# Reordering work between TensorE, VectorE and ScalarE in the quantising stage of a routed two-layer kernel

## The diff under test

Five edits. ScalarE runs one tiny activation as soon as the identity is there. The magnitudes of pair 1, like those of pair 0, are made by VectorE. In pair 1 TensorE does gating(0), turn_q(1) and gating(1) around the first half of product 1, and ScalarE takes its evictions in other places: adapter_high after group 3's scaling in place of group 2's, logits(0) one group later, and so on. Of product 9 six chunks and its short part for the centroids run with pair 6, and two are held. VectorE works out the tables of the tiles before it waits for the placed tokens, and the first token tile is lowered one chunk earlier.

```diff
--- before.py
+++ after.py
@@ -386,8 +386,8 @@
             for p in range(NP):
                 if p + 2 < NP:
                     sp.wait_ge(steps_ready, G * (p + 1))
-                    if p == 0:
-                        sp.wait_ge(first_abs, 1)
+                    if p < 2:
+                        sp.wait_ge(first_abs, p + 1)
                     load_x(p + 2)
                 if p == 2:
 
@@ -397,7 +397,10 @@
                     sp.wait_ge(prod, KC + 1)
                     sp.dma_start(stage[:, 1, :], lora_a.rearrange("a r i -> (a r) i")).then_inc(lora_a_in, 16)
                     for c in range(KC):
-                        sp.wait_ge(raw0_free, c + 1)
+                        if c < KC - 1:
+                            sp.wait_ge(raw0_free, c + 1)
+                        else:
+                            sp.wait_ge(prod, KC + 2)
                         if c >= 4:
                             sp.wait_ge(zero_in[c % 4], 16)
                         sp.dma_start(raw0[:, c, :], ew_v[c]).then_inc(zero_in[c % 4], 16)
@@ -617,6 +620,9 @@
             wide = lambda a: a.rearrange("p b h -> p (b h)")
             spread = lambda a: a.rearrange("p (k c) -> p k c", k=KC)
 
+            act.wait_ge(iota_done, 2)
+            nc.scalar.activation(smx[:, 3, 0:1], ident[:, 0:1], ACT.Copy)
+
             def centroid_columns():
                 act.wait_ge(setup_T, 1)
                 nc.scalar.copy(w2c[:, :, :], spread(main[:, 0, 0:KC * CL])).then_inc(setup_out, 1)
@@ -661,8 +667,20 @@
                     elif g >= 2:
                         w2_rows(g - 2)
                     return
-                if p == 1 and g < 2:
-                    w2_rows(G - 2 + g)
+                if p == 1:
+                    if g < 2:
+                        w2_rows(G - 2 + g)
+                    elif g == 2:
+                        take(0)
+                    elif g == 4:
+                        adapter_high()
+                    elif g == 5:
+                        logits(0)
+                    elif g == 6:
+                        take(1)
+                    elif g == G:
+                        logits(1)
+                    return
                 if g == 2:
                     take(2 * p - 2)
                 elif g == 4:
@@ -672,9 +690,7 @@
                 elif g == 7:
                     logits(2 * p - 1)
                 if g == 3:
-                    if p == 1:
-                        adapter_high()
-                    elif p in MERGED_EARLY:
+                    if p in MERGED_EARLY:
                         merged(MERGED_EARLY[p])
                 elif g == 6 and p == NP - 1:
                     adapter_factor()
@@ -708,9 +724,8 @@
                         act.wait_ge(picked, G * (p - 1) + g + 1)
                         quotient(p, g)
                     if g == 0:
-                        if p == 1:
-                            act.wait_ge(setup_T, KC + 1)
-                        nc.scalar.activation(wide(magnitude[p % 2]), wide(xa[:, p % 2, :, :]), ACT.Abs)
+                        if p >= 2:
+                            nc.scalar.activation(wide(magnitude[p % 2]), wide(xa[:, p % 2, :, :]), ACT.Abs)
                     else:
                         scale(p, g - 1)
                     other(p, g)
@@ -891,7 +906,7 @@
 
                 if (p, g) == (0, 7):
                     constants()
-                elif (p, g) == (1, 3):
+                elif (p, g) == (1, 5):
                     adapter_low()
                 elif (p, g) == (1, 7):
                     biases()
@@ -926,18 +941,22 @@
                             last = V.copy_predicated(row, wide(mask[:, g % 4, :, :]), wide(bucket[g]))
                     last.then_inc(picked, 1)
 
-                if p == 0:
-                    dve.wait_ge(x_first, 32)
-                    V.tensor_scalar(wide(magnitude[0]).bitcast(I32), wide(xa[:, 0, :, :]).bitcast(I32), 0x7fffffff, None,
+                if p < 2:
+                    if p == 0:
+                        dve.wait_ge(x_first, 32)
+                    else:
+                        dve.wait_ge(x_in[1], 16)
+                        dve.wait_ge(setup_T, KC + 1)
+                    V.tensor_scalar(wide(magnitude[p]).bitcast(I32), wide(xa[:, p, :, :]).bitcast(I32), 0x7fffffff, None,
                                     ALU.bitwise_and).then_inc(first_abs, 1)
-                    dve.wait_ge(first_abs, 1)
+                    dve.wait_ge(first_abs, p + 1)
                     above(1)
                 clip(0)
                 for g in range(G):
                     ahead = g + 2 if p == 0 else g + 1
                     if p == 0 and g >= 1:
                         clip(g)
-                    if ahead < G:
+                    if ahead < G and (p, ahead) != (1, 1):
                         above(ahead)
                     if p >= 1 and g + 1 < G:
                         clip(g + 1)
@@ -1021,8 +1040,6 @@
             chain(V.tensor_tensor(mt_cmp[:, :, :], mt_row[:, :].unsqueeze(2).broadcast_to((P, MT, E - 1)),
                                   ends[:, 0:E - 1].unsqueeze(1).broadcast_to((P, MT, E - 1)), ALU.is_ge))
             chain(V.tensor_reduce(mt_exp[:, :], mt_cmp[:, :, :], axis=AX.X, op=ALU.add))
-            dve.wait_ge(placed, 1)
-            V.tensor_copy(toku[:, :], psg[:, 0:MT]).then_inc(routed, 1)
             V.tensor_scalar(mt_need[:, :], mt_exp[:, :], float(KC), 2.0, ALU.mult, ALU.add)
             V.tensor_copy(used[:, :], ends[:, E - 1:E])
             V.tensor_scalar(fills[:, :], ends[:, E - 2:E - 1], float(PARTS), 1.0, ALU.mult, ALU.add)
@@ -1034,6 +1051,8 @@
             chain(V.tensor_copy(mt_exp[:, :], mt_int[:, :]))
             chain(V.tensor_scalar(mt_par[:, :], mt_exp[:, :], float(SLOT1), None, ALU.mult))
             V.tensor_copy(slotu[:, :, :], slots[:, :, :]).then_inc(tables, 1)
+            dve.wait_ge(placed, 1)
+            V.tensor_copy(toku[:, :], psg[:, 0:MT]).then_inc(routed, 1)
 
             V.tensor_scalar(stored[:, 0:1], used[:, :], 1.0, None, ALU.add)
             chain(V.tensor_copy(stored[:, 1:2], used[:, :]))
@@ -1066,7 +1085,7 @@
             for c in range(KC):
                 dve.wait_ge(zero_hi, c + 1)
                 lower(0, c, raw0[:, c, :])
-                if c == KC // 2:
+                if c == KC // 2 - 1:
                     lower_first(0)
             for c in range(KC):
                 dve.wait_ge(zero_hi, KC + c + 1)
@@ -1288,16 +1307,19 @@
                 for k in range(first, end):
                     for o, source in ((main[:, b, 0:NB], raw0[:, k, 0:NB]), (main[:, b, NB:H], raw0[:, k, NB:H])):
                         last = mm(o, stationary(m, k), source, k == 0, k == KC - 1)
-                    if m == KC + 1:
+                    if m == KC + 1 and k < KC - 1:
                         last.then_inc(raw0_free, 1)
-                if end == KC:
+                if m == KC + 1 and end == KC:
+                    last.then_inc(prod, 1)
+                elif end == KC or (m == KC + 1 and end == KC - 2):
                     if m in (1, 2):
                         pe.wait_ge(prod_lo, m)
                     elif m >= 3:
                         pe.wait_ge(prod_out, m - 2)
                     for k in range(KC):
                         last = mm(psg[:, b * CL:(b + 1) * CL], stationary(m, k), w2c[:, k, :], k == 0, k == KC - 1)
-                    last.then_inc(prod, 1)
+                    if m <= KC:
+                        last.then_inc(prod, 1)
 
             def adapter_scores():
                 for k in range(KC):
@@ -1332,21 +1354,25 @@
             pe.wait_ge(setup_out, KC + 1)
             adapter_product(NB, H)
             adapter_scores()
-            for p in range(NP - 1):
+            pe.wait_ge(const_in, 16 * N_CONST)
+            gating(0)
+            turn_q(1)
+            product(1, 0, KC // 2)
+            gating(1)
+            product(1, KC // 2)
+            for p in range(1, NP - 1):
                 m = PRODUCTS[p]
-                if p >= 1:
-                    turn_q(2 * p)
+                turn_q(2 * p)
                 product(m, 0, KC // 2)
                 gating(2 * p)
                 turn_q(2 * p + 1)
-                if p < NP - 2:
-                    product(m, KC // 2)
+                product(m, KC // 2, KC if p < NP - 2 else KC - 2)
                 gating(2 * p + 1)
                 if p in (2, 4):
                     product(m + 1)
             turn_lora()
             pe.wait_ge(picked, G * NP - 2)
-            product(KC + 1, KC // 2)
+            product(KC + 1, KC - 2)
             turn_q(NT - 2)
             turn_q(NT - 1)
             gating(NT - 2)
```

## The program it belongs to

```python
gi = jnp.sum(jnp.abs(x)[..., None] <= thresholds, axis=-1)          # 8 thresholds
idx = jnp.minimum(gi, G - 1)
d = deltas[idx]; zp = zero_points[idx]
x_quant = jnp.clip(jnp.round(x / d) + zp, 0, N_LEVELS - 1)
q = jnp.where(gi == G, 0.0, (x_quant - zp) * d)
logits = jnp.einsum('bsh,he->bse', q, gate_w)
topv, topi = jax.lax.top_k(logits, 2)
w_e = onehot(topi) weighted by softmax(topv)
x = x + jnp.einsum('bsh,eho,bse->bso', q, expert_w, w_e)
base = jnp.einsum('bsi,oi->bso', x, w1) + b1 + scale * lora_delta   # first linear of layer 1
dense = base @ w2.T + b2                                            # second linear of layer 1
out = x + where(query_sel & row_sel, dense, 0)                      # selection by centroids
```

## Where the time went without the edit

| what | us |
|---|---|
| median of 3 runs | 1059.28 |
| the profiled execution's own time | 1059.1 |
| its span | 1057.3 |
| TensorE matmul busy | 901.8 (85%) |
| VectorE busy | 590.9 (56%) |
| ScalarE busy | 470.1 (44%) |
| VectorE busy in 60 to 80 us, of 20 | 14.49 |
| VectorE busy in 180 to 200 us, of 20 | 20.00 |
| one magnitude pass over a pair, by ScalarE / by VectorE | 1.92 / 1.23 |
| last selection of pair 1 ends, with its biases | 104.16 |

### One profiled run, no edit

How to read it: one execution, slowest core, us unless ns; L and a number is a source line. 1 busy time by engine, 2 the same in 40 slices (tenths; PEclk the granted TensorE clock), 3 DMA queues, 4 the chain that set the end, 5 groups by cost and what they waited for, 6 DMA issues and landing times.

```text
span 1057.3 us, 13183 instructions
## 1 busy us (share of the span) xinstructions
PE 901.8 (85%) x4141; PEld 694.7 (66%) x4142; DVE 590.9 (56%) x581; ACT 470.1 (44%) x427; POOL 216.1 (20%) x196
## 2 busy tenths in 40 slices
PE   2684769579477299999999999999993999999997
PEld 2443435345344287888888888888882788887885
DVE  7969999999996899594000003300005344555543
ACT  6979989989983612222232222222224222112220
POOL 3000101001000143354223322332211211222200
PEclk8686879879766589999999999999996999999999
DMA  8413343213044649775222223522227344444410
GB/s 236 133 51 133 122 148 139 83 62 141 21 161 178 241 156 319 259 261 217 99 90 88 79 99 127 178 79 100 80 80 268 120 147 167 167 167 166 151 65 40
DMA packets 50504, 148.43 MB, mean 140 GB/s; under 512 B 15600, under 2 KB 15600, under 8 KB 50288
## 3 DMA queue, kind: packets, MB, share of 16 engines
q1 hardware_dynamic: 32480, 82.73, 22.6%
q0 software_dynamic: 12384, 45.98, 12.6%
q10 hardware_dynamic: 5616, 19.41, 4.6%
HBM read 106.32 MB, written 45.45 MB: 144 GB/s over the span
## 4 chain that ended last, share of the span: by engine, by line
PE 70%; DVE 16%; ACT 6%; issue 4%; DMA 2%; DVEq 0%; ACTq 0%; POOL 0%; POOLq 0%
PE main L1228 60%; DVE qrow L926 7%; PE psg L1228 3%; DVE buckets L907 3%; PE pst L1370 3%; PE psl L1228 2%; ACT buckets L690 2%; ACT buckets L685 2%; PE pst L1424 1%; DVE wslots L1084 1%; DVE mask L902 1%; DMA par<-n_L_cond_scaling_factors 1%; DVE qrow L917 1%; ACT raw L630 1%; PE pst L1319 1%
## 5 line engine op out<-in xcount | busy, mean ns | idle before, releaser
L1228 PE MATMUL main<-wslots,split 128*128 (+1 forms) x2496 | 589.0, 394 | 3.4 <-DVE wslots L1049 2.2
L1228 PEld LDWEIGHTS main<-wslots,split 128*128 128x128 f32 x2496 | 466.2, 189 | 102.9 <-issue 7.6
L762 ACT COPY yout<-main 128x1024 f32<-128x1024 f32 x36 | 36.5, 1013 | 300.0 <-PE main L1228 300.0
L1228 PE MATMUL main<-raw,stage 128*128 128x512 f32 x288 | 139.7, 643 | 11.6 <-DVE qrow L926 8.6
L1084 DVE CAST wslots<-stage 128x1024 fp32r<-128x1024 f32 x48 | 42.7, 890 | 176.3 <-PE main L1228 174.5
L565 POOL TENSOR_TENSOR split<-gring,split 128x1024 fp32r<-128x1024 f32 x34 | 83.6, 2460 | 247.5 <-ACT gring L756 247.5
L1228 PEld LDWEIGHTS main<-raw,stage 128*128 128x128 f32 x288 | 58.9, 210 | 81.7 <-issue 69.4
L926 DVE COPY_PREDICATED qrow<-mask,buckets 128x2048 f32<-128x2048 uint8 x39 | 97.2, 2492 | 0.7
L1095 DVE TENSOR_TENSOR wslots<-wslots 128x1088 fp32r<-128x1088 f32 x8 | 9.9, 1296 | 133.6 <-ACT wslots L828 133.6
L685 ACT ACTIVATE buckets<-xa,par 128x2048 int32<-128x2048 f32 x40 | 80.4, 2011 | 0.0
L690 ACT ACTIVATE buckets<-buckets,par 128x2048 f32<-128x2048 int32 x40 | 79.8, 2005 | 0.0
(11 more groups left out here) (206 smaller groups left out, 931.3 us busy)
## 6 DMA issues: line engine op xcount, KB each, us to landing
stage<-in_L_ffn_expert_w SPq DMA_DIRECT2D x48, 512.0 KB, 5.3
y_dram<-yout ACTq DMA_DIRECT2D x36, 512.0 KB, 2.6
q_dram<-qrow SPq DMA_DIRECT2D x8, 1024.0 KB, 4.6
raw<-in_L_ffn_expert_w SPq DMA_DIRECT2D x16, 512.0 KB, 5.3
stage<-in_x SPq DMA_DIRECT2D x16, 512.0 KB, 5.1
out<-yout SPq DMA_DIRECT2D x16, 512.0 KB, 2.6
xa<-in_x SPq DMA_DIRECT2D x7, 1024.0 KB, 6.4
m_dram<-mev POOLq DMA_DIRECT2D x8, 544.0 KB, 3.0
```

What stands on the lines that cost most here:

```text
L762: nc.scalar.copy(yout[:, b, :], main[:, b, :]).then_inc(y_out, 1)
L1228: return nc.tensor.matmul(o, l, r, start=start, stop=stop)
```

## Measured

Faster: a run takes 1.4% less time than it did.

The kernel after takes 1045.31 us (median of 4 runs, 1044.23 to 1045.79) against 1059.54 us before in the same comparison: the ratio is 0.9859, 95% interval 0.9847 to 0.9871, 14.2 us less. The forecast was 1047.3 us, 1043.5 to 1052.

What follows compares the result with a forecast made beforehand. VectorE was taken to set the pace until about 330 us, with TensorE's long matmul stage behind it; 1.3 + 8.0 + 1.2 + 2.0 + 0.3 = 12.8 us gave 1046.5, eased to 1047.3 us, 8 in 10 between 1043.5 and 1052.

Steps and rivals of the forecast that it cites:

- The table load: Start: the 1.28 us load between the parameters and the first quotient moves into the wait for the parameters; gain 1.3 us.
- The last pair: Pair 7: VectorE's 1.26 us wait, from ScalarE waiting for the turned adapter, which comes about 1.5 us sooner; gain 1.2 us.
- The tail: After the last picks: fewer held matmuls free tile 14's turn at once, but turns and gatings run cold; net gain 2 us.
- The tables: Tile tables ahead of the token wait fill an idle stretch, but the gathers start hardly sooner; gain 0.3 us.
- such waits: Waits that take the place of those removed: a little put back, moving the forecast from 1046.5 to 1047.3 us.
- main term: Pair 1: VectorE's 11.2 us of waits for scaled buckets, less 1.2 of magnitudes and 2.0 of remaining wait; gain 8.0 us.
- The far case: Lowering against gathers, TensorE cold through tail and first tiles, product 1 late: 13 us back, about 1061 us; slower 0.02.

## Looking back

### Why the prediction was right, and where two of its steps missed

**The main cause.** The kernel is 14.2 us faster, about half of it because VectorE no longer waits for ScalarE in the second pair of tiles. VectorE sets the pace until about 330 us and was idle for 11.2 us in that pair, in four waits; one of 2.1 us is left, the 2.0 us that the forecast had kept. With that pair alone put back as it was, the kernel took 1052.7 us against 1045.3 us. The forecast had 8.0 us for this; the lead over the kernel before grew by 8.1 us between the first quotient and the third pair, and putting the pair back cost 7.3 us in the trace and 7.4 us by the medians. The other 0.8 us are not the work of this edit: with the pair back as it was, its third wait was still 2.6 in place of 3.4 us, behind a product of TensorE that took 9.25 us there and 10.08 us in the kernel before. That waits taken from a stage bound by one engine arrive whole at its end was right: the pair put back cost 7.3 us at its own end and 7.5 us at the end of the stage.

**Which part of it.** The forecast blamed both ScalarE's magnitude pass and evictions asked for too soon. Both are real and the second is the larger: with the magnitudes alone back on ScalarE the third pair began 1.9 us later, of the 7.3 us for the whole. The other 5.4 us are the order: TensorE's and the places of the evictions together, which no run took apart.

**The table load.** Forecast 1.3 us, measured 1.34: the first quotient starts at 9.41 in place of 10.75 us, and the 1.28 us load lies at 2.14 us, inside the wait for the parameters, and VectorE's wait for that first bucket fell from 2.59 to 1.31 us. No run put this edit back alone; its size is read from the two traces. The Trainium skill, "ScalarE: Activation LUTs", section "What ACT_TABLE_LOAD costs", gives about 1283 ns for the load itself; both traces agree, 1.28 us.

**The last pair.** Forecast 1.2 us for a 1.26 us wait that would go, as two more chunks of the last product (the ninth) ahead of the adapter's transposes would keep TensorE at its higher clock. It went in that way: the gating ahead of the transposes took 1.90 us in place of 3.58 and the transposes 1.07 in place of 1.95, and with four chunks held again both slow times and a wait of 1.30 us came back. The lead grew by 1.4 us where the wait had been and by 1.5 us in all between the third pair and the last pick; another wait, of 0.55 us at 262 us, went as well.

**The tail, mis-sized.** The forecast took 2.0 us from holding two chunks of the last product in place of four, as it charged the turns (transposes of q) and gatings of the last two tiles for a cold TensorE. The lead grew by 5.0 us from the last pick to the turn of tile 14, the last but one (11.02 to 16.04 us). The two held chunks took 5.52 us where four had taken 9.58, the turns ran at 1.09 us and the first gating at 1.95 us; only the last took 3.55 us, as it had before. So the penalty that the forecast subtracted was not there with two held. The forecast also counted its held matmuls wrongly, four in place of the eight that stand against the sixteen in the trace; that did no harm, as the eight ended 0.66 us before the rows were picked. With no chunk held the turns did cost 0.8 to 0.9 us more each, but the gatings took 1.99 and 2.32 us and the tail was 7.1 us long against 7.0. That these agree is partly chance, as the last gating took anything from 2.18 to 3.55 us in kernels that hold two chunks. What makes two held chunks better than none is mostly upstream: with all eight ahead of the adapter's transposes ScalarE waited 3.5 us for these and VectorE 3.0 us, and the kernel took 1049.9 us. With four held it took 1048.9 us, its profiled execution 1052.5 us. By the trace the edit is worth 6.3 us with its part in pair 7, by the medians 3.6 us; that size stays open.

**The tables, and the price that was not in the sum.** The forecast gave 0.3 us to the tables and left the tile stage out. The tables brought nothing that the traces show: from the last gating's end to the copy of the placed tokens it is 16.3 us with them first and 16.4 us with them behind. What came with them cost more: VectorE's lowering then ran beside GpSimd's gathers, which took 2.0 us each in place of 1.0, the first gathered rows were turned 6.5 in place of 5.5 us behind the copy, and VectorE, which now lowered the first tile one chunk earlier, waited 2.6 us for it. The forecast had named this collision only as a far risk. With tables and first lowering put back VectorE reached the second expert 1.1 us sooner behind the token copy; with the first lowering alone moved back one chunk, also 1.1 us, though the gathers stayed slow. So up to there the early lowering of the first tile is what costs. At the sixth tile the first brings back 1.2 us and the second 0.7 us; the other 0.5 us stay open.

**What was given back.** The lead was 17.6 us at the third tile and 14.6 us at the sixth: TensorE met weights that VectorE had not lowered yet, waits of 2.2 us became 3.6 us, and the clock granted behind the long wait was 0.76 where it had been 1.00. A good part of this only takes back what the first tile had won by running faster; measured from the token copy, the sixth tile is 62.9 us away in the kernel before, 64.5 us after, and 63.3 us with tables and first lowering put back. Another 1.2 us went by the end, 0.3 of it ahead of the second layer. The other 0.9 us was not run down; the timed runs of one and the same kernel lie 0.7 to 4.8 us apart. The forecast had put 0.8 us back for such waits. The gain of the tail that was 3.0 us too small in the forecast, 1.4 us that the first tile ran faster (16.23 to 17.60 us of lead, its granted clock 0.87 in place of 0.78), and the 4.2 us given back nearly cancel. The main term was right by its mechanism; that the whole came so near, 12.8 us summed and 12.0 forecast against 14.2 measured, is in part luck.

**The far case.** It had the gathers slowed, which happened, TensorE cold through the tail, which hardly happened, and TensorE's first product late for the biases that VectorE takes at the end of the second pair. The last did not happen: VectorE's adapter pass at 84.76 us let the short part of that product end at 88.14 us, and the biases were taken at 93.33 us without a wait.

### What to carry to other kernels

Where one engine sets the pace and another feeds it through a list of its own, look for evictions in that list that stand ahead of results not yet made: moving them one place, and the work they wait for ahead, gave 5.4 us here without removing any work. When matmuls are moved out of a tail, look for what they are put in front of: two chunks moved gave 3.6 us or more, four moved lost it again through one set of transposes. When a producer is started earlier, check what it will next wait for, and put no less work ahead of that wait: VectorE stood still for 2.6 us for the first tile, and one more chunk ahead of it gave 1.1 us back.

### What the runs showed of the hardware that was not expected

An indirect gather issued by GpSimd takes 1.01 and 0.97 us when VectorE runs small passes as it starts, and 2.02 and 1.92 us when VectorE already runs lowering passes over 128x1024 without a break (2.01 or 2.02 and 1.92 us in the other five kernels that keep the tables first; 1.01 and 0.97 us in the kernel before and as soon as the tables are put back). The second fast gather ran its last 0.55 us beside a lowering pass and did not slow, so what VectorE does when the gather starts seems to count; no run isolates that. The Trainium skill, "SBUF — State Buffer", section "Who interferes with whom", states that a VectorE instruction with two SBUF inputs contends with a GpSimd instruction that reads SBUF. The rows here fit it: the lowering passes are tensor_tensor with both inputs in SBUF, and the gather reads its row numbers from toku, which lies there.

TensorE's granted clock does not follow its idle time alone. After 14.78 us of idleness the turns of two tiles ran at 0.50 (1.97 and 1.91 us), and the gating right behind them at 0.94 (1.99 us); after 4.02 us of idleness a gating took 3.58 us and the transposes behind it 1.95 us, all at 0.50. And the last gating, the same 16 matmuls behind the same 0.35 us wait, took 3.55 us at 0.50, 2.58 us at 0.71, 2.53 us at 0.73, 2.32 us at 0.79 and 2.18 us at 0.84 in different kernels, four of these five with the same code around it: differences of up to 1.4 us that no edit made on purpose.
